# First rows of the alignment placed through masked rows, last rows added in PSUM

**Profiler page.** The page is one execution under the profiler, slowest core; times in us unless marked ns, Lnnn a source line. Parts: engine busy times, 40 slices in busy tenths (PEclk is TensorE's granted clock), DMA queues, the critical chain, the costliest instruction groups (busy, mean ns, idle before and its releaser), DMA issues.

```text
span 100.6 us, 2278 instructions; the slowest of 8 cores (99.1 to 100.6 us)
## 1 busy us (share of the span) xinstructions
PE 85.2 (85%) x613; PEld 63.3 (63%) x613; DVE 87.4 (87%) x552; ACT 64.2 (64%) x133; POOL 43.4 (43%) x90
## 2 busy tenths in 40 slices
PE   2989989999690999948639999968999999999950
PEld 2879979999450469425218799655644656476840
DVE  4878799399999999999999788879599999998960
ACT  0884892995999826979980051035579999997000
POOL 6468978606000001972100099402407388548400
PEclk9999998558999769999997558999999999999999
DMA  2949940649700000000000000000000000000033
GB/s 51 260 115 254 235 77 11 82 35 218 246 11 0 0 7 0 3 0 0 0 3 0 7 0 0 0 0 0 7 6 4 0 0 3 0 0 7 0 109 99
DMA packets 9384, 4.65 MB, mean 46 GB/s; under 512 B 4266, under 2 KB 9332, under 8 KB 9372
## 3 DMA queue, kind: packets, MB, share of 16 engines
q1 hardware_dynamic: 8244, 3.59, 15.4%
q10 hardware_dynamic: 1000, 0.80, 2.7%
q0 software_dynamic: 128, 0.12, 1.0%
HBM read 3.70 MB, written 0.79 MB: 45 GB/s over the span
## 4 chain that ended last, share of the span: by engine, by line
PE 46%; DVE 43%; issue 4%; DMA 3%; ACT 1%; DVEq 0%
PE bank L1088 12%; PE bank L1124 11%; DVE arena L1301 9%; DVE arena L1317 8%; PE bank L880 6%; PE bank L827 5%; DVE junk L1382 5%; DVE arena L1314 5%; DVE UF L1283 4%; DVE LF L1288 4%; DMA ct<-ctx 3%; PE bank L859 2%; PE bank L834 2%; PE bank L842 1%; DVE xt L1516 1%
## 5 line engine op out<-in xcount | busy, mean ns | idle before, releaser
L827 PE MATMUL bank<-ident,ones 128*128 128x128 f32 x66 | 13.0, 346 | 2.0 <-POOL ones L379 1.8
L973 PE MATMUL bank<-UF,gather 128*128 128x128 f16 x64 | 10.3, 228 | 4.3 <-DVE LF L1288 4.3
L1314 DVE TENSOR_TENSOR_SCAN arena<-arena,Dall 128x33 f32<-128x33 f32 x62 | 13.7, 221 | 0.0
L1301 DVE TENSOR_TENSOR arena<-arena 128x32 f32<-128x32 f32 x70 | 13.5, 193 | 0.0
L1124 PE MATMUL bank<-w,Dall 128*128 128x256 f16 x108 | 13.1, 273 | 0.0
L827 PEld LDWEIGHTS bank<-ident,ones 128*128 128x128 f32 x66 | 11.4, 247 | 2.6 <-POOL ones L379 1.8
L1088 PE MATMUL bank<-xT,w 128*128 128x512 f16 x54 | 12.5, 380 | 0.3 <-ACT xT L562 0.3
L973 PEld LDWEIGHTS bank<-UF,gather 128*128 128x128 f16 x64 | 6.8, 107 | 8.9 <-DVE UF L1283 5.6
L1124 PEld LDWEIGHTS bank<-w,Dall 128*128 128x128 f16 x108 | 10.0, 98 | 3.0 <-issue 1.0
L973 PE MATMUL bank<-LF,gather 128*128 128x128 f16 x64 | 10.3, 228 | 0.0
L1317 DVE STREAM_SHUFFLE arena<-arena 128x1 f32<-128x1 f32 x68 | 10.2, 151 | 0.0
(11 more groups left out here) (284 smaller groups left out, 219.4 us busy)
## 6 DMA issues: line engine op xcount, KB each, us to landing
w1f<-L_ffn_rW SPq DMA_DIRECT2D x2, 512.0 KB, 7.9
w2f<-L_ffn_rW SPq DMA_DIRECT2D x1, 1024.0 KB, 6.3
xt<-x SPq DMA_DIRECT2D x4, 128.0 KB, 4.1
ct<-ctx ACTq DMA_DIRECT2D x4, 128.0 KB, 4.6
lane_rows<-dist SPq DMA_DIRECT2D x4, 64.0 KB, 2.3
out<-xt SPq DMA_DIRECT2D x2, 128.0 KB, 2.4
out<-xt ACTq DMA_DIRECT2D x2, 128.0 KB, 2.5
w1f<-L_ffn_sW SPq DMA_DIRECT2D x1, 128.0 KB, 6.1
```

The source lines that it names most:

```text
L827: nc.tensor.matmul(o, ones[:, :], ident[:, :], start=True, stop=True)
L973: nc.tensor.matmul(pFlags[:, :, W * q:W * q + W], gather[:, kind, q, lanes_of], flags[:, rows, :], start=(n == 2 and kind == 0), stop=(n = ...
L1301: nc.vector.tensor_tensor(M[:, t, 1:W + 1], R[:, t, 1:W + 1], R[:, t, 0:W], ALU.min).then_inc(mrow, 1)
L1314: nc.vector.tensor_tensor_scan(R[:, t + 1, :], M[:, t, :], pFirst[t] if t < EARLY else Dall[:, t, :], BIG, ALU.min, ALU.add).then_inc(cost ...
```

**Timings so far.**

| what | before |
|---|---|
| time, median of 3 runs | 102.39 us |
| profiled execution: its own time | 102.44 us |
| profiled execution: span of the slowest core | 100.6 us |
| busy TensorE, weight load, VectorE, ScalarE, GpSimd | 85.2, 63.3, 87.4, 64.2, 43.4 us |
| steps of the recurrence (first scan to last flags) | 14.56 to 52.5 us of the span |
| mean granted TensorE clock, 13.9 to 20.2 us | 0.72 |
| mean granted TensorE clock, 53.0 to 56.5 us | 0.68 |

**Task.**

```python
def align_one(small, large):              # 128 context rows, 128 layer-normed x rows, 256 wide
    D = pairwise_euclidean(small, large)  # 128 x 128
    R[i, j] = D[i, j] + min(R[i-1, j], R[i, j-1], R[i-1, j-1])
    path = backtrack(R)                   # from the last corner to the origin
    return zeros.at[j_idx].add(small[i_idx])
x = x + tanh(g_xattn) * align(ctx, layernorm(x))        # for each batch item
x = x + tanh(g_ffn) * moe(layernorm(x))   # shared expert + top 2 of 8 experts, 256 -> 128 -> 256
```

**Change tried.** At the start, steps 0 and 1 still have one one-hot product each, but each result is released by itself. For steps 2 and 3, VectorE multiplies the packed roots by row masks (`is_row`), so that all other rows are zero, and TensorE places both steps at once with 66 columns per product, its weights naming only the lane (`lane_of`). For steps 4 to 7, ScalarE makes eight such masked copies (`third`). The 20 products become 11, of which 9 are 66 columns wide. On ScalarE two context means and then the transfer `receive(act, 1, 0)` come behind the copies, and `first_squares` behind these. At the end the eight shuffles of last rows and the sum on VectorE give way to eight float32 products into a PSUM bank (`pTotal`) that `max` and `max_index` read; the two small operations for `wback` and `outg` go behind the last step; `max` goes ahead of `codes(0, 1)`. The dummy products (`raise_clock`) ahead of the walk go from 6 and 3 to 1 and 1.

```diff
+        lane_of = sb("lane_of", [P, QB - 1 + P])
+        is_row = sb("is_row", [P, SIDE])
...
+        second_rows = sb("second_rows", [P, 2, LAG, W + 1])
+        third_rows = sb("third_rows", [P, QB, 2 * LAG, W + 1])
...
-        FIRST = [(0, 1), (2, 3), (4, 5), (6,), (7,)]
-        pFirst = [bank[b][:, 64 * n:64 * n + W + 1] for b, times in zip((5, 6, 7, 4, 1), FIRST) for n in range(len(times))]
+        FIRST = [(0,), (1,), (2, 3), (4, 5), (6, 7)]
+        pRows = [bank[b][:, 0:(W + 1) * len(times)] for b, times in zip((5, 6, 7, 4, 1), FIRST)]
+        pFirst = [pRows[n][:, (W + 1) * k:(W + 1) * k + W + 1] for n, times in enumerate(FIRST) for k in range(len(times))]
...
+        pTotal = bank[4][:, 0:2 * S].rearrange("p (s a) -> p s a", a=2)
...
+            def third(r):
+                blocks = [q for q in range(QB) if r in range(2 * LAG - LAG * q, 4 * LAG - LAG * q)]
+                at = third_rows[:, blocks[0], r + LAG * blocks[0] - 2 * LAG, :]
+                act.wait_ge(edge_c, 1)
+                act.wait_ge(packed_r, 2)
+                act.wait_ge(home_r, 1)
+                nc.scalar.mul(bass.AP(at.tensor, at.offset, [list(at.ap[0]), [(2 * LAG + LAG) * (W + 1), len(blocks)], [1, W + 1]]),
+                              packed[:, blocks[0]:blocks[-1] + 1, :], is_row[:, r:r + 1]).then_inc(third_r, 1)
...
             packed_roots()
+            for r in range(4 * LAG):
+                third(r)
...
+            def last_lanes(half):
+                act.wait_ge(consts, 3)
+                nc.scalar.mul(last_of[:, half, :, :].rearrange("p q (b u) -> p q b u", b=B),
+                               ident[:, :].rearrange("p (b l) -> p l b", b=B)[:, SIDE * half:SIDE * half + QB, :]
+                               .unsqueeze(3).to_broadcast([P, QB, B, QUAD]), -1.0).then_inc(spread_r, 1)
...
+            context_mean(1)
+            context_mean(2)
+            receive(act, 1, 0)
             first_squares(0)
-            receive(act, 1, 0)
             first_squares(1)
             nc.scalar.preload_act_table_set("silu_and_others")
             gate_tanh()
             stretches()
-            for b in range(1, B):
-                context_mean(b)
+            context_mean(3)
             first_total()
+            last_lanes(0)
+            last_lanes(1)
             first_identity()
             first_weights_high()
             turned_weights()
...
-            def first_rows(times):
+            def first_row(t):
                 pe.wait_ge(packed_r, 2)
-                pe.wait_ge(windows_r, 3)
-                for t in times:
-                    of = [(q, t - LAG * q) for q in range(QB) if t >= LAG * q]
-                    for q, r in of:
-                        left = QB - 1 + QB * (r % QB) - q
-                        mm = nc.tensor.matmul(pFirst[t], row_of[:, r // QB, left:left + P], packed[:, q, :], start=(q == 0),
-                                              stop=(q == len(of) - 1))
+                pe.wait_ge(windows_r, 2)
+                left = QB - 1 + QB * t
+                nc.tensor.matmul(pFirst[t], row_of[:, left:left + P], packed[:, 0, :], start=True, stop=True).then_inc(first_ps, 1)
+            def lanes_of(q):
+                return lane_of[:, QB - 1 - q:QB - 1 - q + P]
+            def second_pair():
+                pe.wait_ge(home_r, 3)
+                for q in range(2):
+                    mm = nc.tensor.matmul(pRows[2], lanes_of(q), second_rows[:, q, :, :], start=(q == 0), stop=(q == 1))
+                mm.then_inc(first_ps, 1)
+            def third_pairs(n):
+                pe.wait_ge(third_r, 6 + 2 * n)
+                blocks = range(3 + n)
+                for q in blocks:
+                    mm = nc.tensor.matmul(pRows[3 + n], lanes_of(q), third_rows[:, q, LAG * n:LAG * n + LAG, :], start=(q == 0),
+                                          stop=(q == blocks[-1]))
                 mm.then_inc(first_ps, 1)
...
-            for times in FIRST:
-                first_rows(times)
+            first_row(0)
+            first_row(1)
+            second_pair()
+            third_pairs(0)
+            third_pairs(1)
...
-            pe.wait_ge(sq1_r, 2)
-            pe.wait_ge(csum_r, 1)
-            for k in range(2):
-                mm = nc.tensor.matmul(pSum0, ones[:, :], wpart[:, k, 0:1], start=(k == 0), stop=(k == 1))
-            mm.then_inc(psum0_r, 1)
+            def first_sum():
+                pe.wait_ge(sq1_r, 2)
+                pe.wait_ge(csum_r, 1)
+                for k in range(2):
+                    mm = nc.tensor.matmul(pSum0, ones[:, :], wpart[:, k, 0:1], start=(k == 0), stop=(k == 1))
+                mm.then_inc(psum0_r, 1)
...
+            def last_rows(q):
+                pe.wait_ge(costs, HS + LAG * q)
+                pe.wait_ge(wsum_r, 6)
+                pe.wait_ge(spread_r, 2)
+                row = HS + LAG * q
+                end, top = R[:, row, W:W + 1], R[:, row, 0:1]
+                across = bass.AP(end.tensor, end.offset, [list(end.ap[0]), [-1, W], [0, 2]])
+                pairs = bass.AP(top.tensor, top.offset, [list(top.ap[0]), [1, W], [1, 2]])
+                nc.tensor.matmul(pTotal[:, S - W * q - W:S - W * q, :], last_of[:, 0, q, :], across, start=(q == 0), stop=True,
+                                 skip_group_check=True)
+                nc.tensor.matmul(pTotal[:, W * q:W * q + W, :], last_of[:, 1, q, :], pairs, start=False, stop=True,
+                                 skip_group_check=True).then_inc(ends, 1)
...
+                if n >= HS // 2:
+                    last_rows(n - HS // 2)
                 take(n)
                 if n == NPAIR:
                     tilted(0, 1)
                 if n == 6:
                     turn_weights()
+                if n == 4:
+                    first_sum()
...
-                if n in (28, 30):
-                    centred_copy((n - 28) // 2)
-            raise_clock(6, bank[3][:, 0:P])
+                if n in (29, 31):
+                    centred_copy((n - 29) // 2)
+            raise_clock(1, bank[3][:, 0:P])
             pe.wait_ge(compose, 2)
-            raise_clock(3, bank[3][:, 0:P])
+            raise_clock(1, bank[3][:, 0:P])
             pe.wait_ge(compose, 5)
             tilted(1, GROUP)
             pe.wait_ge(centl_r, 2)
             pe.wait_ge(through_r, 1)
-            pe.wait_ge(spread_r, 2)
...
+            def homes():
+                dve.wait_ge(consts, 4)
+                nc.vector.tensor_reduce(is_row[:, :], ident[:, :].rearrange("p (n r) -> p r n", r=SIDE), AX.X, ALU.add).then_inc(home_r, 1)
+                dve.wait_ge(early_c, 3)
+                nc.vector.tensor_reduce(lane_of[:, QB - 1:QB - 1 + P].rearrange("p (b s r) -> p s b r", b=B, s=2)[:, :, :, 0],
+                                        ident[:, :].rearrange("p (s b r) -> p s b r", s=2, b=B), AX.X, ALU.add).then_inc(home_r, 1)
...
-            def last_rows(q):
-                row = HS + LAG * q
-                nc.vector.stream_shuffle(endA[:, W * q:W * q + W], R[:, row, 1:W + 1], [q] * QUAD).then_inc(ends, 1)
-                nc.vector.stream_shuffle(endB[:, 1 + W * q:1 + W * q + W], R[:, row, 1:W + 1],
-                                         [SIDE + q] * QUAD).then_inc(ends, 1)
+            def second():
+                dve.wait_ge(packed_r, 2)
+                dve.wait_ge(home_r, 1)
+                at = is_row[:, LAG:LAG + 1]
+                nc.vector.tensor_tensor(second_rows[:, :, :, :], packed[:, 0:2, :].unsqueeze(2).to_broadcast([P, 2, LAG, W + 1]),
+                                        bass.AP(at.tensor, at.offset, [list(at.ap[0]), [-LAG, 2], [1, LAG], [0, W + 1]]),
+                                        ALU.mult).then_inc(home_r, 1)
+            second()
             for t in range(T):
...
-                if t == HS - 4:
-                    dve.wait_ge(wscale_r, 3)
-                    dve.wait_ge(ws0_r, 1)
-                    dve.wait_ge(ws3_r, 1)
-                    nc.vector.reciprocal(wback[:, :], wscale[:, :]).then_inc(prep_c, 1)
-                if t == HS - 2:
-                    dve.wait_ge(gt_r, 1)
-                    dve.wait_ge(prep_c, 2)
-                    nc.vector.tensor_tensor(outg[:, :], gtanh[:, :], wback[:, 3:5], ALU.mult).then_inc(prep_c, 1)
-                if t > HS and (t - HS) % LAG == 1 % LAG:
-                    last_rows((t - HS) // LAG)
             dve.wait_ge(costs, T)
             lefts(NPAIR - 1)
-            last_rows(QB - 1)
-            dve.wait_ge(ends, 2 * QB)
-            final, first = endA[:, S - 1:S], endB[:, 0:1]
-            nc.vector.scalar_tensor_tensor(out=total[:, :, :],
-                                           in0=bass.AP(final.tensor, final.offset, [list(final.ap[0]), [-1, S], [0, 2]]),
-                                           scalar=-1.0,
-                                           in1=bass.AP(first.tensor, first.offset, [list(first.ap[0]), [1, S], [1, 2]]),
```

(45 more changed lines are left out.)

**Forecast.** VectorE was taken to bound the recurrence at 0.51 us per step, TensorE only the first eight steps. Savings of 1.4 + 0.6 + 0.5 = 2.5 us, all on the path, went with a forecast of 99.9 us, range 98.9 to 101.5.

**Effect.** The edit hardly moved the run time (-0.42%).

| | before | after |
|---|---|---|
| time, median | 102.78 us (20 runs, 102.24 to 104.07) | 102.30 us (20 runs, 101.60 to 102.90) |
| ratio after to before | | 0.9958, 95% interval 0.9937 to 0.9978 |
| profiled execution, its own time | 102.44 us | 102.42 us |
| span of the slowest core | 100.6 us (core 3) | 100.3 us (cores 1 and 5) |
| span of the fastest core | 99.1 us | 97.4 us |

The change makes the kernel about 0.4 us faster, where 2.5 us were forecast. In each of the 20 executions after the change a core with an odd number ended last.

A forecast was written before the change was run, and what follows sets the result against it.

The forecast's parts named there:

- 1.4 us at the start: Steps 0 to 7 at VectorE's pace: 2.05 us less, minus about 0.35 for its masked copy and 0.3 for the transfer.
- 0.6 at the end of the steps: Three shuffle pairs leave the steps, about 0.1 us per shuffle; last pair and sum go; product chain costs about 0.5.
- 0.5 for the dummy products: Ahead of the second scan of codes: with 2 dummies instead of 9, nearly all of VectorE's 0.54 us tilt-product wait goes.
- the term for the transfer: At step 8, due near 19: transfer on ScalarE's queue leaves about 0.4 us later, step 8 may wait about 0.3 us.
- TensorE's part: At the start: 11 products, 22 passes, take about 3.4 us, where 40 passes took 6.20 us.
- the masked copies came in time: Ahead of step 4: ScalarE's six copies of about 0.25 us, then three products of 0.31, finish when step 4 is due.
- VectorE's own masked copy: At the start, VectorE's masking of rows was to cost about 0.35 us.
- ScalarE has slack: During the steps: ScalarE ends its preparations later against an earlier end of the steps, but has slack; no size given.
- the 0.5 that was counted: At the end of the steps: the product chain from the last scan to `max` costs about 0.5 us.
- its adverse case: Behind the walk TensorE stays at half clock, the transfer holds step 8 over a microsecond, ScalarE's delay reaches flags: 103.5 us.

The follow-up runs named there:

- the start alone: Kernel before with only masked first rows, 11 products and the new ScalarE and TensorE order; last rows, sum and dummies as before: 103.14 us, ratio 1.0046.
- the end alone: Kernel before with only last rows in PSUM, wback and outg behind the last step, centred copies placed later; all dummies kept: 102.23 us, ratio 0.9957.

**Why the prediction was wrong.**

The direction was right, 102.78 to 102.30 us, but the forecast of 99.9 us (98.9 to 101.5) missed. It summed 1.4 us at the start, 0.6 at the end of the steps and 0.5 for the dummy products.

**The main cause: the transfers of the distances through DRAM release step 8, and on the cores that end last they land no earlier than TensorE's old products ended.** Before the change, TensorE's products let step 8 scan 6.87 us after the packed roots on the slowest core; after it, the steps were ready early but step 8 waited 1.73 us for the transfer and came 6.85 us after the roots. When steps 8 to 11 of the changed kernel read rows already in PSUM and the wait was put off to step 12, the kernel took 101.40 us (ratio 0.9888 instead of 0.9958); the same done to the kernel before gave nothing (0.9991, interval 0.9958 to 1.0023). So before, TensorE's products covered the transfer, and after, it was bare. This gives back 0.7 to 0.9 us of the 2 us that were missing; the rest lies in the parts below.

**The step that failed** is the term for the transfer: step 8, due near 19, "may wait for it, about 0.3 us". It was due at 19.43 on the slowest core and waited 1.73 us. The prediction feared that the copies on ScalarE would delay the read on ScalarE's queue, but that read was issued at the same moment as SyncE's first (16.56 us). What came last was the second read on SyncE's queue, 3.57 us after its start, behind 2.80 us for the write to DRAM and 0.75 us of issue. The trace before did not show this coming. There the four reads that step 8 needs had landed at 19.20 on the slowest core, 5.36 us after the packed roots. With that distance step 8 of the changed kernel would have waited about 0.4 us, an estimate from this distance, the end of the roots at 14.31 and the 0.17 us from the landing to the scan; so 0.3 us was a fair size for what could be read. In the changed kernel the last of them landed at 20.99, 6.68 us after the roots. In all five kernels with the new start (masked copies and the new order on ScalarE) the reads took 4.2 to 4.7 us from the first issue on cores 1, 3, 5 and 7, and 3.0 to 3.5 on the others; in the three kernels with the old start 3.0 to 3.8 on all. The new start makes them late, and why, and why only on the odd cores, is open.

The Trainium skill, DMA: Bandwidth & Descriptors, section "Anatomy of one DMA — SWDGE (gpsimd) path", gives a transfer issued by GpSimd a fixed cost of about 2.0 us, most of it the write receipt, whatever the size. This trace agrees in the order of size: the 16 KB read that GpSimd issued took 2.6 us to land.

**What the start gained is on the cores that the metric does not see.** In the mean of 20 executions the even cores end at 98.3 us and the odd ones at 99.6, where it was 99.9 and 100.2 before. With the wait for the transfers taken away it is 98.2 and 98.5.

**TensorE's part was right in the main.** The eleven products that replaced twenty took 3.07 us of passes on the slowest core against a forecast 3.4, the masked copies came in time (eight in 1.98 us against an estimated 2.0), the steps took 0.53 us each, and none waited for a product. On cores 3 and 7 one step did, 0.36 and 0.43 us. From the packed roots to step 8 the mean of the cores fell from 6.34 to 5.16 us once the transfers were out of the way, a gain of 1.18; the sum had 1.4 after its allowance of 0.3 for the transfer, 1.7 without one. It was made for the slowest core, where TensorE's clock was 0.72 in that stretch; on cores 5 to 7 of the kernel before the clock was 0.85 or more and step 8 came only 5.5 to 5.6 us after the roots, so there was less to gain. VectorE's own masked copy took 0.28 us against a forecast 0.35.

**"ScalarE has slack" was wrong in the half of the change that made it late.** With the start alone and the old end, the kernel took 103.14 us, ratio 1.0046 (interval 1.0016 to 1.0076): the reciprocal in step 60 waited up to 1.12 us, on three cores 0.5 or more, for a scale that GpSimd finished late. With that reciprocal and the small product behind it moved behind the steps, the wait was gone and the ratio was 0.9949 (0.9907 to 0.9990). The full change moves these two operations as well, and no reciprocal waits in it. How many microseconds the move is worth there was not measured by itself.

**The end was mis-sized for the whole change.** The sum had 0.6 us for shuffles and sum; step 8 to the first `down`, the operation behind the place of the crossing, fell by 0.29 us on the slowest core (33.06 to 32.77). With the end alone it is 32.5 us on the four cores where `max` did not have to wait, about 0.5 less than on these cores before; on the other four `max` waited 0.9 to 1.0 us for the last-row products. In the whole change two things eat at it: the steps 16 to 69 are 0.3 us longer with the new start (26.95 against 26.65 us in the mean), of which 0.2 us is one pause behind step 22, and the products from the end of the last scan (52.39) to `max` (53.14) take 0.75 us, not the 0.5 that was counted.

**The dummy products: the wait went, but not because they went.** The wait for the tilt product was forecast to give nearly all of its 0.54 us and is down to 0.13. It is gone too with all nine dummies in place, in the changed kernel (ratio 0.9931) and with the end alone (0.9957), where the granted clock from 53.0 to 56.5 us is 1.00, 2.4 GHz, instead of 0.68, with last-row products on TensorE before that. Taking the dummies away gave nothing on top: 0.9958 without, 0.9931 with them, within their intervals. On the two slowest cores it had a price that the prediction named only as its adverse case: the clock from 60 to 63 us was 0.61 and 0.64, TensorE reached the product for V at 64.61 us on one of them instead of 64.10 on the slowest core before, and VectorE waited 0.56 and 0.43 us for V. The Trainium skill, TensorE: Matmul & The Clock Gate, section "What's actually happening", says that the clock follows how busy the array has been recently, with 1.2 and 2.4 GHz as its two states. The trace agrees: after 1.61 busy us of 3.50 the clock is 0.50 from 56.5 to 60 us, and after two stretches without idle time it is 1.00 from 63 to 66.

What is left of the gain can't be divided further. On the slowest core nothing was gained from the packed roots to V, 50.5 us before and after; its shorter span comes from behind V, where the last writes of the result took 1.8 us instead of 2.4. The end alone measured 0.9957 (0.9915 to 0.9999), the whole change 0.9958, and the whole with all dummies in place 0.9931 (0.9902 to 0.9960). So in the slowest core's time, what the start adds to the end is not separable from nothing.

**What to carry to other kernels.**

Before counting the gain of a wait that goes, list every other release of the same instruction with its landing time: the profile names only the one that came last, and here four reads that had landed 1.5 us earlier stood hidden behind it. Do not take that landing time as fixed either: the same reads landed 1.3 us later, counted from the roots, once the work around them had changed. When the slowest core hardly moves, look at the others: here half of them gained 1.6 us, and that pointed at the one read that held the rest. And when an engine's early work is pushed back, look for the small operation in the critical loop that needs its last result: a reciprocal of 0.18 us stood in the way for 1.12 us.

**What the runs showed of the hardware.**

- The same reads of one kernel land at different times on different cores: after the change step 8 scans from 19.05 us (core 2, 0.13 us of waiting) to 21.31 us (core 1, 1.94 us). With the new start the four cores with odd numbers got theirs about 1.2 us later than the even ones in all five traces; with the old start there was no such split.
- TensorE's granted clock ahead of the walk follows what it does in the last steps: last-row products of about 0.7 us in each pair of steps went with a clock of 1.00 instead of 0.68 from 53.0 to 56.5 us, and the same 18 dummy passes took 2.64 us instead of 3.46 us. The passes of the first rows start 0.213 us apart at half clock and 0.112 at full clock, with 33 columns as with 66.
- The last writes of the result, 128 KB each, took 1.8 us on the cores of the changed kernel and 2.4 us on the slowest core before. The odd cores end 1.3 us after the even ones there; whether writing at different times is the reason was not tried.
- The walk over the tables takes 6.12 us on every core of the kernel before, 6.24 us in the changed kernel, with a granted clock of 0.50 to 0.61 as with 1.00, and 6.47 us with the end of the change alone. The runs do not show why.
